# Five score banks, a bank for the queries, and whole groups of values in a fused attention and expert kernel

## The diff under test

The ring of scores has five banks from step 48 of its units on, and the waits on VectorE follow it: a burst's second step now waits for the first unit of the step just before it in the ring. From chunk 8 the queries go to `ps_t[1]`; they are projected two chunks ahead, right behind the half of the output projection, and ScalarE copies them one step group later. The two parts of a chunk's values are issued back to back. The waits that guard `ps_a` against routing move from the queries to the output projection. The last four steps' transposes take other banks.

```diff
+QUERIES_T = HP
-            return ps_s[u % 4] if u < 2 * BURST else (ps_s + ps_t)[(u - 2 * BURST) % 6]
+            return ps_s[u % 4] if u < 2 * BURST else (ps_s + ps_t)[(u - 2 * BURST) % 5]
+        def q_bank(c):
+            return ps_a if c < QUERIES_T else ps_t[1]
-            return (ps_t, ps_s[0:2], ps_s[2:4], ps_t)[d - LAST_DUO]
+            return ((ps_s[3], ps_t[1]), (ps_t[0], ps_s[0]), (ps_s[1], ps_s[2]), (ps_s[3], ps_t[1]))[d - LAST_DUO]
...
-                if n % 4 == 2 and n // 4 + 1 < CHUNKS:
+                if n % 4 == 2 and n // 4 + 1 < QUERIES_T:
                     queries(n // 4 + 1)
...
                 if n < DUOS:
                     exps(n)
+                if n % 4 == 0 and QUERIES_T < n // 4 + 2 <= CHUNKS:
+                    queries(n // 4 + 1)
...
                 if d == BURST + 2:
                     pe.wait_ge(xnT_ready, 2 * NR)
-                elif d >= 2:
-                    pe.wait_ge(masked_ready, 2 * d - (4 if d > BURST + 2 else 2))
+                if d >= 2:
+                    pe.wait_ge(masked_ready, 2 * d - (3 if d >= BURST + 2 else 2))
...
-                if n % 4 == 1:
+                if n % 4 == 2 or n < 4 * QUERIES_T and n % 4 == 1:
                     if halves_before(n):
                         pe.wait_ge(x2_ready, halves_before(n))
-                    if s == 10:
+                    if s in (10, 11):
                         pe.wait_ge(rowsT_ready, 2 * r + 2)
...
                 if n % 4 == 2 and 0 <= (n - 18) // 4 < CHUNKS:
-                    pe.wait_ge(q_ready, min(n // 4 + 2, CHUNKS))
+                    if n < 4 * QUERIES_T:
+                        pe.wait_ge(q_ready, min(n // 4 + 2, QUERIES_T))
...
-                if n % 4 == 3 and 0 <= (n - 11) // 4 < CHUNKS - 1:
-                    probs_v((n - 11) // 4, 0)
+                if n % 4 == 3 and QUERIES_T <= n // 4 + 2 < CHUNKS:
+                    c = n // 4 + 2
+                    if c == HP:
+                        pe.wait_ge(xnT_ready, 2 * NR)
+                    pe.wait_ge(q_ready, c)
+                    queries(c)
                 if n % 4 == 0 and 0 <= (n - 12) // 4 < CHUNKS - 1:
+                    probs_v((n - 12) // 4, 0)
                     probs_v((n - 12) // 4, 1)
```

More of the change, by code:

```diff
@@ L679, in queries @@
                 act.wait_ge(q_ps, c + 1)
-                act.copy(qT[:, c % 2, :], ps_a[:, :]).then_inc(q_ready, 1)
+                act.copy(qT[:, c % 2, :], q_bank(c)[:, :]).then_inc(q_ready, 1)
             def move_xnT(c):
@@ L1329, in queries @@
                 for k in range(KT):
-                    mm = pe.matmul(ps_a[:, :], wq_sb[:, k, p * P:(p + 1) * P], xnT[:, k, i * GQ:(i + 1) * GQ],
+                    mm = pe.matmul(q_bank(c)[:, :], wq_sb[:, k, p * P:(p + 1) * P], xnT[:, k, i * GQ:(i + 1) * GQ],
                                    start=(k == 0), stop=(k == KT - 1))
@@ L1407, in turn @@
                 pe.wait_ge(masked_ready, min(2 * d + 4, 2 * DUOS))
+                pe.wait_ge(q_ready, CHUNKS)
                 if d == DUOS - 1:
@@ L1470, in step_of @@
                     transpose_xn(2 * (n - XN_STEP) + 3)
-                if n % 4 == 1:
+                if n % 4 == 2 or n < 4 * QUERIES_T and n % 4 == 1:
                     if halves_before(n):
                         pe.wait_ge(x2_ready, halves_before(n))
-                    if s == 10:
+                    if s in (10, 11):
                         pe.wait_ge(rowsT_ready, 2 * r + 2)
-                    if s == 14:
+                    if s in (14, 15):
                         pe.wait_ge(logits_ready, r + 1)
-                    if s == 18:
+                    if s in (18, 19):
                         pe.wait_ge(counts_ready, r + 1)
+                if n % 4 == 1:
                     if n // 4 + 1 == 4:
                         pe.wait_ge(w_in[1], 16)
-                    if n // 4 + 1 == HP:
-                        pe.wait_ge(xnT_ready, 2 * NR)
-                    if n // 4 + 1 < CHUNKS:
+                    if n // 4 + 1 < QUERIES_T:
                         queries(n // 4 + 1)
                 if n % 4 == 2 and 0 <= (n - 18) // 4 < CHUNKS:
-                    pe.wait_ge(q_ready, min(n // 4 + 2, CHUNKS))
+                    if n < 4 * QUERIES_T:
+                        pe.wait_ge(q_ready, min(n // 4 + 2, QUERIES_T))
                     if n == 18:
```

## What the kernel has to compute

```python
x = x + tanh(g_xattn[0]) * xattn(layernorm(x), ctx, mask, Wq, Wk, Wv, Wo)
#   q, k, v = projections, per head;  scores = q k^T / 8, masked with finfo.min;  softmax(scores) v, then @ Wo
x = x + tanh(g_ffn[0]) * ffn(layernorm(x), Wg, W1, W2, W3)
#   gate = x Wg^T; top 2 of 8; out += (silu(x W1^T) * (x W2^T)) W3^T * softmax weight
```

## The kernel as it stood

| | |
|---|---|
| median of 3 runs | 635.34 us (633.62 to 635.78) |
| the profiled execution's own time | 633.89 us |
| its span | 632.0 us |
| PE busy | 598.9 us (95%) |
| DVE busy | 408.3 us (65%) |
| POOL busy | 308.9 us (49%) |
| ACT busy | 274.1 us (43%) |
| granted clock, mean | 0.994 |
| chain that ended last, share of PE | 75% |

### Profiler output for the unedited kernel

One profiled execution on the slowest core, in us unless ns is written; L12 is line 12 of the kernel. 1 busy time (PEld: TensorE's weight loads), 2 busy tenths in 40 slices (PEclk: granted clock), 3 DMA queues, 4 the chain that ended last, 5 costly groups with the idle time before them and its releaser, 6 DMA issues.

```text
span 632.0 us, 10915 instructions
## 1 busy us (share of the span) xinstructions
PE 598.9 (95%) x2882; PEld 338.5 (54%) x2883; DVE 408.3 (65%) x1266; ACT 274.1 (43%) x713; POOL 308.9 (49%) x272
## 2 busy tenths in 40 slices
PE   4899999999999999999999998979999999999993
PEld 2444455555546555555554555536666566665562
DVE  3578978898987888988899977237452223322231
ACT  2755665656465565655655554212322211222210
POOL 3643545555564697564696564503364222222221
PEclk9999999999999999999999999989999999999998
DMA  8944576685866779676688675999566433333322
GB/s 314 319 109 108 115 157 157 145 180 126 177 141 164 168 180 210 138 160 172 137 202 189 139 165 131 279 337 273 143 151 134 60 55 47 51 51 50 44 26 26
DMA packets 113969, 93.72 MB, mean 148 GB/s; under 512 B 38512, under 2 KB 107504, under 8 KB 113904
## 3 DMA queue, kind: packets, MB, share of 16 engines
q1 hardware_dynamic: 91824, 70.37, 46.1%
q10 hardware_dynamic: 15360, 13.64, 9.6%
q0 software_dynamic: 6720, 8.95, 8.5%
HBM read 27.72 MB, written 12.36 MB: 63 GB/s over the span
## 4 chain that ended last, share of the span: by engine, by line
PE 75%; DVE 10%; issue 4%; ACT 4%; SPq 3%; DMA 2%; ACTq 1%; POOLq 0%; DVEq 0%
PE ps_s L1612 20%; PE ps_o L1432 12%; PE ps_o L1640 9%; PE ps_s L1387 8%; PE ps_a L1330 7%; PE ps_a L1442 7%; DVE blocksT L1122 4%; DVE probs L1110 3%; PE ps_t L1387 3%; PE ps_t L1633 2%; PE ps_o L1400 2%; ACT probs L716 2%; SPq L410 1%; PE ps_a L1361 1%; PE ps_t L1323 1%
## 5 line engine op out<-in xcount | busy, mean ns | idle before, releaser
L591 POOL TENSOR_TENSOR probs<-probs,inv_sum 128x802 f32<-128x802 f32 x128 | 195.2, 1526 | 145.8 <-DVE inv_sum L1099 144.7
L716 ACT ACTIVATE probs<-probs,neg_max 128x401 f32<-128x401 f32 x256 | 159.3, 624 | 125.0 <-DVE neg_max L1110 125.0
L1612 PE MATMUL ps_s<-w_sb,xgT 128*128 x288 | 137.1, 600 | 3.9 <-SPq L400 3.9
L1122 DVE STREAM_TRANSPOSE blocksT<-probs 128x832 f32<-128x832 f32 x124 | 128.9, 1039 | 0.0
L642 POOL DMA_INDIRECT out_dram<-yg,ids x36 | 56.1, 1559 | 148.2 <-DVE yg L1280 141.0
L1110 DVE CUSTOM_DVE_ANT_0 probs<-ps_s,biases 128x401 f32<-128x401 f32 x188 | 100.1, 570 | 33.0 <-PE ps_s L1387 31.9
L1432 PE MATMUL ps_o<-probsT,v_sb 128*64 128x512 f32 x496 | 119.7, 604 | 0.0
L852 ACT COPY gatedT<-ps_t 128x512 f32<-128x512 f32 x36 | 21.1, 586 | 151.6 <-PE ps_t L1633 151.6
L1270 DVE TENSOR_TENSOR gated<-ps_s,silu 128x512 f32<-128x512 f32 x36 | 24.9, 691 | 93.3 <-PE ps_s L1612 88.8
L1387 PEld LDWEIGHTS ps_s<-kT,qT 64*128 64x128 f32 x752 | 62.1, 186 | 40.7 <-issue 30.9
L1387 PE MATMUL ps_s<-kT,qT 64*128 64x201 f32 (+1 forms) x752 | 82.4, 345 | 0.7 <-ACT qT L680 0.7
(11 more groups left out here) (164 smaller groups left out, 501.5 us busy)
## 6 DMA issues: line engine op xcount, KB each, us to landing
probsT<-blocksT SPq DMA_DIRECT2D x276, 96.0 KB
probsT<-blocksT SPq DMA_DIRECT2D x92, 128.0 KB
probsT<-blocksT ACTq DMA_DIRECT2D x96, 96.0 KB
xg_blocks<-x_regrouped SPq DMA_DIRECT2D x156, 32.0 KB, 2.1
probsT<-blocksT ACTq DMA_DIRECT2D x32, 128.0 KB
w_sb<-W1T_dram SPq DMA_DIRECT2D x8, 512.0 KB, 5.3
w_sb<-W2T_dram SPq DMA_DIRECT2D x8, 512.0 KB, 6.0
w_sb<-W3T_dram SPq DMA_DIRECT2D x8, 512.0 KB, 7.9
```

The costliest lines, as they stand in the source:

```text
L591: pool.tensor_tensor(duo, duo, inv_sum[:, u:u + 2].unsqueeze(2).to_broadcast([P, 2, LASTK]), ALU.mult)\
L716: act.activation(probs[:, b, 0:LASTK], probs[:, b, 0:LASTK], ACT.Exp, bias=neg_max[:, b:b + 1], scale=-1.0, accum_out=sum_exp[:, b:b + 1]) ...
L1122: dve.transpose(blocksT[:, c % 2, :, :, t * 32:(t + 1) * 32].rearrange("p c u n -> p u c n"), probs[:, u:u + 2, :].rearrange("p u (c n) -> ...
L1612: mm = pe.matmul(bank[:, :], xgT[:, buf, k, :], w_sb[:, bass.ds(expert, 1), (n * KT + k) * FH:(n * KT + k + 1) * FH].squeeze(1), start=(k ...
```

## A guess before measuring

TensorE was taken to bound the kernel where the change acts. Values' boundaries 3.2 + queries' boundary 2.4 + waits 3.0 - ring 2.8 = 5.8 us gained, to 629.5 us; range 625.5 to 635.0 us, 8 times in 10.

## Timing with the edit

The kernel now needs 1.2% less time.

The kernel after takes 627.19 us (median of 4 runs, 626.95 to 627.46), 0.9876 of the 635.46 us of the kernel before (4 runs of the same comparison), with a 95% interval of 0.9857 to 0.9895. A second comparison on another occasion gave 0.9893 (0.9866 to 0.992). The profiled execution's own time is 626.95 us, 6.9 us less than that of before. Executions of the kernel before range from 631.54 to 637.07 us, the longer ones at a lower mean granted clock (0.988 against 0.995), so the 8.3 us between the medians hold 1.3 us that the two traces do not show.

A forecast was written before the change was run, and what follows sets the result against it.

The forecast's parts named there:

- Boundaries around the values: In attention, joining the two parts of a chunk's values saves 0.13 us a chunk, over some 25 chunks about 3.2 us.
- Queries behind the output projection: Queries directly behind the output projection join two groups of one tile shape: 0.1 us a chunk, over 24 chunks 2.4 us.
- Waits of the queries, 3.0 us: Queries in their own bank no longer wait for ScalarE to empty the bank shared with routing: 3.0 us gained.
- The ring, 2.8 us lost: While routing runs, VectorE's lag in the smaller ring makes PE wait: about seven chunks at 0.4 us, 2.8 us lost.
- the way to a slower kernel that the forecast called the strongest: Each burst's second step waits for VectorE in plain chunks too: 0.3 us on 48 bursts, 14.4 us, giving 641 us.

## Review

### Why the prediction of 629.5 us was right, and which of its terms were not

The change made the kernel faster, 635.46 to 627.19 us, mainly because TensorE changes its tile shape four times in a plain chunk instead of six: the chunk fell from 10.69 to 10.35 us, with the same matmuls. In the traces twelve such chunks make 4.3 of the 6.9 us. (A chunk is a pair of heads for 512 rows; a plain one has no routing in it.) The forecast was a gain of 5.8 us, to 629.5 us, in a range of 625.5 to 635.0; direction, main mechanism and range held. Its terms fared as follows.

**Boundaries around the values: right.** The forecast was 0.13 us a chunk, from eight matmuls in 1.86 us against sixteen in 3.59. Joined values alone brought a plain chunk from 10.69 to 10.54 us, and splitting them in the new kernel brought it from 10.35 to 10.49. The forecast took the saving for some 25 chunks; undisturbed it shows in the twelve plain ones, and in the others it is mixed with waits.

**Queries behind the output projection: right in kind, sized at half.** The estimate was 0.1 us a chunk. With joined values in both, the plain chunk is 10.54 us with the queries elsewhere and 10.35 behind the output projection, so 0.19. Both groups became shorter, the output projection from 1.93 to 1.84 us and the queries from 1.92 to 1.81. An extra small matmul between the two cost 0.22 us a chunk in their shape and 0.55 with half the rows: 0.165 us for each change of shape.

What a change does is seen in PEld, the weight loads. In the kernel before, the queries stood behind the values, another shape, and their first matmul starts at 254.35. PEld there (start, us):

```profile
254.35 0.30 PEld L1330 LDWEIGHTS ps_a<-xnT,wq_sb 128*128 128x128 f32 x2 [0.81 <-issue]
```

PEld in the kernel after, where the queries' first matmul starts at 243.97:

```profile
242.13 1.59 PEld L1449 LDWEIGHTS ps_a<-wo_sb,oT 128*128 128x128 f32 x8 [0.24 <-issue]
243.75 0.41 PEld L1336 LDWEIGHTS ps_t<-xnT,wq_sb 128*128 128x128 f32 x2
244.40 0.19 PEld L1336 LDWEIGHTS ps_t<-xnT,wq_sb 128*128 128x128 f32 x1 [0.24 <-issue]
...
245.77 0.64 PEld L1393 LDWEIGHTS ps_s<-kT,qT 64*128 64x128 f32 x8 [0.76 <-issue]
```

Behind a group of the same shape the weights are loaded 0.22 us ahead of their matmul, while the output projection still runs. At each change of shape in these lines (254.35, 242.13, 245.77) the load begins with its matmul, within 0.01 us. The idle time of PEld ahead of it, 0.24 to 0.81 us, is not the price: 0.24 us stand between the loads of one group too. The Trainium skill, "TensorEngine Tiling (Array Packing)", section Key Properties, says that changing the tiling mode drains the engine; these loads agree with that, and the price here is 0.165 us. It says this of the mode, "not just tile": the values alternate between two tiles of one shape, and sixteen of them in a row pay once.

**Waits of the queries, 3.0 us: this step failed.** The forecast was that queries in a bank of their own no longer wait for routing, and that this gains 3.0 us. The bank did remove these waits, but others took their place. With the first half of the values gone from behind the output projection, only the 1.8 us of the queries, and in the last chunk nothing, separate routing from the projection, and the routing's matmuls on TensorE wait for VectorE's residual: 3.7 us. One of these waits, 1.37 us in the last chunk, was followed by a stretch at a granted clock of 0.55, in which scores took 2.96 us instead of 1.63; that chunk went from 10.66 to 13.58 us. When the logits went to another bank, wait and low clock both vanished, the chunk took 10.31 us, and the kernel 625.1. The cause is that the forecast put no cost to joining the values, whose first half had covered the residual. Joining them alone, in the old order, made the kernel slower, 640.36 us, since PE waited 1.59 and 0.84 us at each routing and ran at a lower clock behind two of the three; and splitting them again in the new kernel cost nothing on the whole, 627.9 us, with no wait left at the routing.

**The ring, 2.8 us lost: near in size, its cause only in part shown.** The forecast was that VectorE, busy during routing, falls behind a ring of five banks in some seven chunks, at 0.4 us each. In the kernel after, TensorE waits for VectorE's masks five times between 130 and 380 us, three of them in the first chunk of a routing. The five chunks take 10.83 to 11.38 us instead of 10.35, 3.2 us together. How much of that is the ring's was not tried: in the new order the sixth bank holds the queries, and the same chunks took 10.85 to 11.43 us in the kernel before, which has no such waits. In the old order five banks alone cost nothing (1.0011 of before, 0.9991 to 1.003), and in the new one even four cost only some 2 us. What matters more is that the bursts are evenly spaced: with the queries back behind the values, five banks took 11.27 us a plain chunk and the kernel 647.03. So the way to a slower kernel that the forecast called the strongest, a wait for VectorE in every plain chunk, exists, but in an order of groups that the change avoids.

Two terms were off in opposite directions, the waits some 3 us too good and the queries' boundary some 2 us (0.09 on 24 chunks) too bad, and the low clock in the last chunk was in no term. That the sum still came out 2.5 us from the measured gain of 8.3, and 1.1 from the 6.9 of the traces, is in part luck. Of the 6.9 us, 5.4 lie between the second output projection and the chunk behind the last routing's logits; the 1.5 ahead of that and behind it belong to no part of the change that a run shows.

### What to carry to other kernels

On a TensorE that is never idle, count the changes of tile shape in the repeating order of groups: here each cost 0.165 us, so groups of one shape belong side by side. But look also at what a moved group used to cover: a half of the values that cost 0.15 us as a boundary was worth 0.7 us as cover for the routing (the chunk with the routing transposes took 11.67 us with it and 12.36 without), and the kernel with the lowest median (623.51 us) joins the values in plain chunks and splits them beside the routing. A smaller ring cost little here as long as its consumer got its bursts evenly: a plain chunk took 10.38 us with four banks and 10.35 with five.

### What was unexpected in the hardware

A wait of PE of 1.37 us, in a stretch of 4 us of which it was busy for 2.63, was followed by 3 us at a mean granted clock of 0.55, most of them at the lower of its two levels (1.2 and 2.4 GHz). The chunk took 13.58 us with the wait and 10.31 without it, more than twice the wait itself; without it the clock stayed at 1.00 in the same place. In all five traces with this wait, of the kernel after twice and of three variants of it, the clock fell behind it, but not for equally long. Over the 8 us from the start of the logits its mean was 0.79 in the kernel after and 0.57 in the kernel with four banks, where the chunk took 15.20 us. Shorter waits need not bring the low clock: where the values alone were joined, the same waits (1.59, 0.77 and 0.84 us) stand in each of three routings, and the clock fell behind the first and the third only. The chunk with the logits took 14.97 us in the first routing and 13.33 in the second, so the low clock cost 1.6 us there. What decides whether it falls, and for how long, is not shown.
